# Moving loads, table splits, index splits and the count between and inside the passes of a graph kernel

### What is the reference?

```python
# first network: one pass over the edges, sum by row
x_j = node_features[col]                                    # gather 16 features by edge
m = einsum('ei,ej,ijh->eh', x_j, edge_attr_8, W_msg_tp) * norm
m = silu(m) @ W_msg_lin * norm
agg = segment_sum(m, row, num_segments=n_nodes)
u = einsum('ni,nh,ihk->nk', node_features, agg, W_upd_tp) * norm
x = layernorm(x + node_features + silu(u) @ W_upd_lin * norm)
# second network: three passes over the edges, mean by dst
for Wn, bn, Wr, b in layers:
    w = relu(edge_attr_16 @ Wn + bn).reshape(E, 16, 16)
    msg = einsum('ei,eio->eo', h[src], w)
    cnt = segment_sum(ones, dst)
    h = segment_sum(msg, dst) / maximum(cnt, 1)[:, None] + h @ Wr + b
out = layernorm(x + h)
```

### What does the change do?

- The edge features of the first network are loaded in two transfers: groups 0 to 2 at the start, the rest inside the first round.
- The sixteen transfers of constants and weights ("late") are issued after the rounds of the first pass instead of before them.
- At the start VectorE copies the weights of the rows and splits the table before it makes the first columns.
- The split of the destination indices moves from ahead of the update's products to behind them; its scratch is a part of `prod` instead of `onehot`. GpSimd clears the one-hots.
- TensorE reads the layer's weights in place; the copies `w_now`, `bdr_now` and `br_now` go away. ScalarE splits the table ahead of the copies of the rows and of its table load, and TensorE issues the first group's weights ahead of its wait for the table parts.
- In the second pass the count is closed ahead of the last group's scatter, and the reciprocals stand ahead of the wait for that scatter.

```diff
+EA0_FIRST = 3 * G * F_EDGE0
...
-        bdr_now = sb("bdr_now", [P, P])
-        br_now = sb("br_now", [P, 1])
-        w_now = sb("w_now", [KROWS, FF], bf16)
+        dst_tmp = prod[:, 1, 0:TILES].bitcast(i32)
...
-            sp.dma_start(ea0_all[:], ea0).then_inc(S["ea0_in"], 16)
+            sp.dma_start(ea0_all[:, 0:EA0_FIRST], ea0[:, 0:EA0_FIRST]).then_inc(S["ea0_first_in"], 16)
...
             sp.dma_start(ys[:], ea1[:, 0:CH1]).then_inc(S["ys_in"], 16)
+            def first_round(i, start=False):
+                sp.wait_ge(S["cols_made"], i + 1)
+                load_hi(i + 1)
+                for b in range(2):
+                    sp.wait_ge(S["x_mask_done"], upto(i * 2 + b, 1, 1))
+                    load_lo(i + 1, b, 1)
+                if start:
+                    sp.dma_start(ea0_all[:, EA0_FIRST:], ea0[:, EA0_FIRST:]).then_inc(S["ea0_in"], 16)
+                store_columns(i + 1)
+                sp.wait_ge(S["y_sub2"], i + 1)
+                store_parts(parts1, yh[:], ym[:], yl[:], i, CH1, S["y_out"])
+                sp.dma_start(ys[:], ea1[:, bass.ds(i * CH1 + CH1, CH1)]).then_inc(S["ys_in"], 16)
+            first_round(0, start=True)
+            with sp.Fori(0, ROUNDS - 1) as i:
+                first_round(i + 1)
             sp.wait_ge(S["lane_zeroed"], 1)
             for dst, src in late:
                 sp.dma_start(dst, src).then_inc(S["loads_late"], 16)
-            with sp.Fori(0, ROUNDS) as i:
...
+            pool.wait_ge(S["pass_done"], 1)
+            nc.gpsimd.memset(onehot[:], 0.0).then_inc(S["matrix_zeroed"], 1)
...
             dve.sem_inc(S["hi_src_ready"], 1)
-            make_columns(0)
-            dve.wait_ge(S["x_n_in"], 16)
-            table_parts(1)
-            nc.vector.tensor_tensor(x2_n[:], tab_n[:], tab_n[:], ALU.add).then_inc(S["x2_ready"], 1)
             dve.wait_ge(S["w_y_in"], 16)
             nc.vector.tensor_copy(w_y[:]..., w_y_raw...).then_inc(S["w_y_ready"], 1)
+            dve.wait_ge(S["x_n_in"], 16)
+            table_parts(1)
+            make_columns(0)
+            nc.vector.tensor_tensor(x2_n[:], tab_n[:], tab_n[:], ALU.add).then_inc(S["x2_ready"], 1)
...
             split_weights(0, LAYERS * FF, 0)
-            dve.wait_ge(S["pass_done"], 1)
-            split_hi("dst", STEP, AT_MATCH)
-            nc.vector.memset(onehot[:], 0.0).then_inc(S["hi_dst_ready"], 1)
+            dve.sem_inc(S["weights_split"], 1)
...                                      # behind the eight products of the update
+            dve.wait_ge(S["pass_done"], 1)
+            split_hi("dst", dst_tmp, STEP, AT_MATCH)
+            dve.sem_inc(S["hi_dst_ready"], 1)
...                                      # VectorE, the three layers
                 table_parts(l + 2)
+                dve.wait_ge(S["x1_ready"], 1)
                 mask_src(l * GROUPS + GROUPS, l * ROUNDS + ROUNDS, 0)
...
                 spread_group(end, 1)
-                dve.wait_ge(S["scat_done"], upto(end, 1, 1))
                 if l == 0:
                     dve.wait_ge(S["counted"], 1)
...
                     dve.wait_ge(S["rc_chain"], 3)
+                dve.wait_ge(S["scat_done"], upto(end, 1, 1))
                 nc.vector.tensor_tensor(y_t[:], acc[:, 0:HI], rc_t[:], ALU.mult).then_inc(S["scaled"], 1)
...                                      # ScalarE, first pass
             def first_group(g, u, b, behind=True, ahead=True):
+                if b == 0 and behind:
+                    act.wait_ge(S["ea0_in"], 16)
...
-            act.wait_ge(S["ea0_in"], 16)
+            act.wait_ge(S["ea0_first_in"], 16)
...                                      # ScalarE, the three layers
-                act.wait_ge(S["h_ready"], l + 1)
-                nc.scalar.activation(w_now[:], wpart[:, l * FF:(l + 1) * FF], ACT.Copy)
-                nc.scalar.activation(bdr_now[:], bdr[:, l, :], ACT.Copy)
-                nc.scalar.activation(br_now[:], br[:, l:l + 1], ACT.Copy).then_inc(S["w_copied"], 1)
+                if l == 0:
+                    copy_rows(h_t, S["h_ready"])
                 act.wait_ge(S["tab_sub1"], l + 2)
                 nc.scalar.activation(tab_parts[:, 1, :], tab_rest[:], ACT.Copy).then_inc(S["tab_mid"], 1)
+                if l == 0:
+                    copy_rows(x1_t, S["x1_ready"])
+                    nc.scalar.preload_act_table(ACT.Abs_reciprocal_sqrt)
+                    act.wait_ge(S["hi_dst_ready"], 1)
+                    act.wait_ge(S["matrix_zeroed"], 1)
...                                      # TensorE, scatter and the three layers
+                    if end:
+                        clear(q0[:, 0:HI], False).then_inc(S["counted"], 1)
                 for n in range(3):
+                    if k == 1 and end and n == 2:
+                        pe.wait_ge(S["rc_chain"], 1)
+                        nc.tensor.matmul(w_ps[1][:, 0:HI], lane_rows[:], counts[:], start=True, stop=True).then_inc(S["cnt_mm"], 1)
...
-                weights(g0, u0, 0)
+                weights(g0, u0, 0, k)
+                pe.wait_ge(S["parts_ready"], k + 1)
                 fetch(g0, u0, 0)
...
             for l in range(LAYERS):
-                pe.wait_ge(S["w_copied"], l + 1)
-                pe.wait_ge(S["parts_ready"], l + 2)
+                pe.wait_ge(S["weights_split"], 1)
                 edge_pass(l + 1)
```

More of the change, by code:

```diff
@@ L180, in gnn_kernel @@
         mask_ps = q1[:].bitcast(bf16)[:, 0:2 * LO * G].rearrange("p (b c) -> p b c", b=2)
-        names = """ea0_in count_masked counted lane_zeroed loads_late bdt_in iota_in idx_src_in idx_dst_in zeroed prep prod_done red_done
+        names = """ea0_in ea0_first_in count_masked counted lane_zeroed loads_late bdt_in iota_in idx_src_in idx_dst_in zeroed prep prod_done red_done
             silu_done s_ready oh_dve oh_act dist_done w_done  scat_done   y_mm x_in
             y_copied y_written ys_in y_high y_sub1 y_mid y_sub2 y_out table_written
-            w_copied pass_done agg_ready aggn_mm aggn_ready tp_mm tp_prod tp_red
+            weights_split matrix_zeroed x1_ready pass_done agg_ready aggn_mm aggn_ready tp_mm tp_prod tp_red
             us_ready us_tr ust_ready upd_mm y_ready mean_mm d_ready sq_ready var_mm std_ready
@@ L259, in _ @@
             sp.dma_start(ys[:], ea1[:, 0:CH1]).then_inc(S["ys_in"], 16)
-            sp.wait_ge(S["lane_zeroed"], 1)
-            for dst, src in late:
-                sp.dma_start(dst, src).then_inc(S["loads_late"], 16)
-            with sp.Fori(0, ROUNDS) as i:
+            def first_round(i, start=False):
                 sp.wait_ge(S["cols_made"], i + 1)
@@ L275, in _ @@
                 sp.dma_start(ys[:], ea1[:, bass.ds(i * CH1 + CH1, CH1)]).then_inc(S["ys_in"], 16)
+            first_round(0, start=True)
+            with sp.Fori(0, ROUNDS - 1) as i:
+                first_round(i + 1)
+            sp.wait_ge(S["lane_zeroed"], 1)
+            for dst, src in late:
+                sp.dma_start(dst, src).then_inc(S["loads_late"], 16)
             sp.wait_ge(S["prod_done"], upto(GROUPS - 1, 2, 2))
@@ L402, in mask_x, with split_hi @@
                     in1=w_ps[0][:, b * 512:b * 512 + N_FETCH[b] * P].rearrange("p (t e) -> p t e", e=P), op0=ALU.is_equal, op1=ALU.mult).then_inc(S["x_mask_done"], 1)
-            def split_hi(k, step, at_match):
-                link(nc.vector.tensor_scalar(tmp_i[:], idx[k][:, 0:TILES], 3, None, ALU.arith_shift_right))
-                link(nc.vector.tensor_copy(hi_f[:], tmp_i[:]))
+            def split_hi(k, tmp, step, at_match):
+                link(nc.vector.tensor_scalar(tmp, idx[k][:, 0:TILES], 3, None, ALU.arith_shift_right))
+                link(nc.vector.tensor_copy(hi_f[:], tmp))
                 link(nc.vector.tensor_scalar(neg_hi[:], hi_f[:], -step, at_match, ALU.mult, ALU.add))
             dve.wait_ge(S["idx_src_in"], 16)
-            split_hi("src", 1.0, 0.0)
+            split_hi("src", tmp_i, 1.0, 0.0)
             dve.wait_ge(S["idx_dst_in"], 16)
@@ L667, in _ @@
                 dve.wait_ge(S["root_mm"], l + 1)
-                nc.vector.scalar_tensor_tensor(out=h_t[:], in0=w_ps[0][:, 0:HI], scalar=br_now[:], in1=y_t[:],
+                nc.vector.scalar_tensor_tensor(out=h_t[:], in0=w_ps[0][:, 0:HI], scalar=br[:, l:l + 1], in1=y_t[:],
                                                op0=ALU.add, op1=ALU.add).then_inc(S["h_ready"], 1)
@@ L782, in _, with copy_rows @@
             act.dma_start(table.rearrange("(p n) f -> p (n f)", n=32), tab_n[:]).then_inc(S["table_written"], 16)
[L785 to L791, removed]
+            def copy_rows(to, done):
+                act.wait_ge(S["rows_tr"], 1)
+                nc.scalar.activation(to[:].rearrange("q (p c) -> q c p", c=4),
+                                     q1[:, 0:HI].rearrange("q (c p) -> q c p", c=4), ACT.Copy).then_inc(done, 1)
             def matches(g, local, b):
@@ L858, in _, with weights @@
                 last.then_inc(S["y_mm"], 1)
-            def weights(g, u, b):
```

(8 more changed lines are left out.)

### What did one profiled run look like?

How to read it: one execution, slowest core, us unless ns; L and a number is a source line. 1 busy time by engine, 2 the same in 40 slices (tenths; PEclk the granted TensorE clock), 3 DMA queues, 4 the chain that set the end, 5 groups by cost and what they waited for, 6 DMA issues and landing times.

```text
span 3129.3 us, 71535 instructions
## 1 busy us (share of the span) xinstructions
PE 2756.2 (88%) x18947; PEld 2211.8 (71%) x18947; DVE 2939.9 (94%) x5278; ACT 2097.4 (67%) x4546; POOL 2247.0 (72%) x2359
## 2 busy tenths in 40 slices
PE   4888887778699999999989999999997999999998
PEld 3666666666477777777767777777776777777776
DVE  5899999999799999999979999999997999999998
ACT  4888888888366666666646666666665666666665
POOL 4777777777277777777747777777775777777774
PEclk7999999999889999999989999999998999999999
DMA  7554444444222232323223232222222322323221
GB/s 171 130 131 136 132 134 134 132 132 132 63 68 69 66 71 66 72 66 71 66 49 72 66 71 66 71 66 68 70 60 62 71 67 66 72 66 71 67 66 45
DMA packets 262920, 262.28 MB, mean 84 GB/s; under 512 B 60712, under 2 KB 185048, under 8 KB 262628
## 3 DMA queue, kind: packets, MB, share of 16 engines
q1 hardware_dynamic: 186836, 205.94, 21.8%
q0 software_dynamic: 75488, 54.16, 11.9%
q10 hardware_dynamic: 560, 1.81, 0.2%
HBM read 219.51 MB, written 42.15 MB: 84 GB/s over the span
## 4 chain that ended last, share of the span: by engine, by line
DVE 42%; issue 22%; DVEq 5%; PE 2%; ACT 2%; DMA 0%; POOL 0%; ACTq 0%
DVE prod L441 17%; DVE msg L476 11%; DVE spread L511 8%; DVE x_masked L530 1%; ACT parts L725 1%; DVE rest L482 1%; DVE q L501 1%; PE acc L929 1%; DVEq L438 1%; DVEq L435 1%; DVEq L501 1%; DVEq L509 1%; DVEq L648 0%; DVE parts L488 0%; DVEq L526 0%
## 5 line engine op out<-in xcount | busy, mean ns | idle before, releaser
L311 POOL DMA_INDIRECT xg<-node_table,idx_src x1764 | 1668.5, 946 | 636.8 <-issue 525.1
L929 PE MATMUL acc<-onehot,spread 128*128 128x392 bf16 x9408 | 1655.3, 333 | 77.4 <-DVE spread L511 76.5
L798 ACT ACTIVATE onehot<-iota,neg_hi 128x392 uint8<-128x392 f16 x2352 | 1239.6, 612 | 643.6 <-PE acc L929 643.6
L929 PEld LDWEIGHTS acc<-onehot,spread 128*128 128x128 bf16 x9408 | 1339.9, 146 | 330.9 <-DVE spread L511 89.7
L476 DVE TENSOR_REDUCE msg<-prod 128x128 f32<-128x2048 f32 (+1 forms) x392 | 788.6, 2012 | 0.1
L511 DVE TENSOR_TENSOR spread<-q,parts 128x1024 bf16<-128x1024 bf16 x1176 | 736.6, 681 | 0.2 <-ACT parts L720 0.2
L441 DVE SCALAR_TENSOR_TENSOR prod<-w_ps,xg 128x512 f32<-128x512 f32 x1176 | 727.6, 680 | 6.0 <-DMA xg<-node_table,idx_src 5.6
L311 POOL DMA_INDIRECT yg<-y_table,idx_dst x588 | 576.4, 980 | 217.0 <-issue 176.2
L868 PE MATMUL w_ps<-w_now,ea 112*128 112x256 bf16 x2352 | 364.0, 279 | 135.6 <-DVE prod L441 125.7
L881 PE MATMUL cnt<-cols_now,tab_parts 98*128 98x256 bf16 x3528 | 443.6, 276 | 2.3 <-ACT xg L804 2.3
L881 PEld LDWEIGHTS cnt<-cols_now,tab_parts 98*128 98x128 bf16 x3528 | 348.1, 99 | 67.8 <-issue 2.7
(11 more groups left out here) (125 smaller groups left out, 1165.7 us busy)
## 6 DMA issues: line engine op xcount, KB each, us to landing
cols_now<-one_hot_columns SPq DMA_DIRECT2D x294, 196.0 KB
ea<-edge_parts SPq DMA_DIRECT2D x294, 192.0 KB
xg<-node_table,idx_src POOLq DMA_INDIRECT x1764
lo_all<-lo_rows SPq DMA_DIRECT2D x394, 64.0 KB
one_hot_columns<-cols_new SPq DMA_DIRECT2D x50, 392.0 KB
hi_all<-hi_rows SPq DMA_DIRECT2D x50, 196.0 KB
yg<-y_table,idx_dst POOLq DMA_INDIRECT x588
edge_parts<-yh SPq DMA_DIRECT2D x147, 64.0 KB
```

Source lines behind the costliest of these rows:

```text
L311: pool.indirect_dma_start(out=to[:, b, t * width:(t + 1) * width], out_offset=None, in_=rows, in_offset=bass.IndirectOffsetOnAxis(ap=idx[w ...
L798: ins = nc.scalar.activation(high_byte[:, b, t], iota[:], ACT.Abs_reciprocal_sqrt, scale=STEP, bias=neg_hi[:, bass.ds(local * G + t, 1)])
L929: last = nc.tensor.matmul(acc[:, 0:HI], columns_of[:, :, t], onehot[:, b, t, :], start=False, stop=end and n == 2 and t == G - 1)
```

### How fast was the old version?

| what | before |
|---|---|
| median of three runs | 3125.47 us |
| the profiled execution: time | 3131.39 us |
| the profiled execution: span | 3129.3 us |
| mean granted clock | 0.97 |
| VectorE busy | 2939.9 us (94%) |
| TensorE busy | 2756.2 us (88%) |
| GpSimd busy | 2247.0 us (72%) |
| ScalarE busy | 2097.4 us (67%) |
| first pass, first products to last gather | 51.8 to 796.6 us |
| between first and second pass, last scatter to first products | 809.2 to 861.9 us |
| second pass, first products to end of scatter | 861.9 to 1603.1 us |

### What was expected?

The prediction took GpSimd's chain of gathers to bound the passes. Start 9, between passes 0, early count 2.4 and pass starts 2 summed to 13.4 us saved, so 3112 us, 8 times in 10 between 3102 and 3121.

### Did it help?

About level: a run takes 0.22% less time than it did.

The changed kernel takes 3114.94 us (median of 20 runs, 3111.86 to 3121.09) against 3121.44 us for the kernel before in the same jobs (20 runs, 3119.34 to 3126.38). The ratio is 0.9978, with a 95% interval of 0.9971 to 0.9984: faster by 0.22%, some 6.5 us.

A forecast was written before the change was run, and what follows sets the result against it.

The forecast's parts named there:

- The early count: Second pass: about half of the 4.83 us between the count's copy and the scaling leaves the path, some 2.4 us.
- The start: First pass's start: without the late loads, first products near 36 us, nearly all of 12 us saved, 3 kept back: 9.
- Between first and second pass: Before the update's products: index split and clearing leave the path, later weight load and split take it back: zero, give or take 4.
- the 5.3 us won: Between first and second pass: the 5.3 us filled by index split and clearing, from operand ready (814.98) to products' start (820.28).
- The starts of passes: Parts and weights ahead of the fetch bring TensorE forward about 2 us; counted 1 us for second pass, half for each other.
- premise that gathers bound all passes: All passes: GpSimd's chain of gathers sets the pace; starting gathers sooner or keeping them going moves the end.
- way to a slower kernel: Late loads and weights land some 15 us late, startup stall stays: about 3132 us; slower by over 0.2% had chance 0.05.

### Why was the prediction right in direction and twice too large?

The kernel took 3114.94 us and the forecast was 3112, within its range, but that flatters it. The forecast took 13.4 us off 3125.47 us. In the longer comparison the kernel before took 3121.44 us, so the gain timed was 6.5 us. That the end time came close is partly luck: the kernel before was timed 4 us lower, and a start of the second pass that gave about 5 us where 1 was forecast made up for part of a start of the kernel that gave next to nothing where 9 were.

The main cause of the measured gain is the new order at the start of the second pass: ScalarE begins to split the node table before it copies the row tables and loads its function table, and TensorE issues the first group's weights ahead of its wait for the parts of that table. With that order alone put back, the kernel took 0.9995 of the time before (0.9986 to 1.0004) instead of 0.9978 (0.9971 to 0.9984): about 5 us of the gain. The early count is the likely second piece, about 2.5 us, though its size is not clear of the noise. The new loads and order of the start, tried alone, gave 0.9997 (0.9988 to 1.0006), and everything else alone gave 0.9980 (0.9971 to 0.9989).

Step by step:

- **The start, forecast at 9 us, was the step that failed.** The forecast said that nearly all of GpSimd's stall of 12.05 us in the gathers would go with the late loads, and kept back 3 us for the 3 MB of features that now land in the same stretch. That price was mis-sized. The load took 16.8 us to land; VectorE waited 7.59 us for gathers issued beside it and 4.75 us for columns queued behind it, and GpSimd stood idle for 3.33 and 6.65 us. With that load left out, the kernel was 7 us faster (0.9955 of the time before, 0.9942 to 0.9969). The stall was for the most part not removed but put behind another load. A gain that was not forecast, the first gather 4.3 us earlier, was met by one loss behind the pass: with the new loads and order of the start alone, the weights that are now loaded late held the update's products back to 14.0 us behind the pass instead of 11.1.
- **Between first and second pass, forecast at zero, the size was right and the reason half of it.** The products came 11.3 us behind the pass instead of 11.1. The forecast blamed the late loads for taking back the 5.3 us won. They do delay the operand of VectorE's product: TensorE waited for the update's weights, loaded behind them, until 3.3 us behind the pass, and the operand was ready 10.7 us behind it instead of 5.8. But with the loads left early and the rest of the change made, the products still came 9.6 us behind the pass, and with VectorE instead of GpSimd clearing the one-hots in that kernel, 6.2 us. GpSimd's clearing of 5.3 to 5.6 us held one VectorE instruction for 3.5 to 4.7 us. In the changed kernel both costs end together: VectorE was free at 813.1 us and its operand ready at 812.8, so that undoing one alone there would probably show little; no run tried it. The Trainium skill, in "SBUF — State Buffer", section "SBUF: two separate sides", says that VectorE and GpSimd share a pair of ports under "an exclusive lock, not a bandwidth split". The trace agrees: the held instruction lasted until 0.14 us after the clearing and did not merely run slower, while two instructions of another kind ran beside the clearing at their usual 1.39 us for the two.
- **The early count, forecast at 2.4 us, fits the forecast:** 2.4 us in the traces (from the last scatter to the next gather 12.4 us instead of 14.8) and about 2.5 us by times with the count put back. But the intervals of those times overlap (0.9986, 0.9977 to 0.9995, against 0.9978, 0.9971 to 0.9984), and with the count back the whole second pass was only 1.0 us longer, so the size stays open.
- **The starts of passes, forecast at 1 us for the second pass and half a microsecond for each other, failed both ways.** The forecast held that gathers pace these starts, by a row in which products waited 2.05 us for gathers. That row is from the third pass. At the start of the second, VectorE had waited 5.26 us for TensorE's fetch, and the next products followed without a wait for gathers. With the old order put back the second pass took 759.7 us from its first gather to that of the third instead of 755.1, so this start gained about 5 us; the third pass, where the row belongs, gained nothing (751.8 us against 752.0).
- **The forecast's premise that gathers bound all passes was too broad.** Between its first products and its end, VectorE in the second pass of the kernel before waited for other engines for about 4 us in 740, none of it for gathers; what starts VectorE sooner moved the end, until the products waited for the gather itself, as they do now. The chain of waits of the kernel before gave GpSimd 0% and VectorE 42%, and the forecast had passed over that line.
- **The forecast's way to a slower kernel** (late loads landing some 15 us after they were needed, about 3132 us in all) did not happen: in the changed kernel VectorE waited 2.14 us for the late weights and TensorE 2.94 us for the update's. Its other half, that the features' second load leaves the stall at the start as it was, came nearly true.

What stays open is how much sooner the first pass ends. The profiled execution of the kernel before was 7 us or more above the medians of its runs, and that of the changed kernel 1.4 us, so the traces show 15.2 us where times show 6.5. With the old loads the first pass ended at 809.2, 809.7 and 804.3 us in three profiles, with the new ones (the features loaded in full) at 802.0, 800.1, 806.1 and 802.3. The first two of the old ones are from executions 4 us and more above their medians; the third, and the new ones at 800.1 and 802.3, from executions 1 to 2 us below theirs. By these three the new loads end the pass some 2 to 4 us sooner, an estimate from one profile each, and the wait for the late weights behind it takes 2 to 3 us back.

### What carries over to other kernels?

Moving a large load away from a stall is a gain only if it lands where nothing waits: see what will be queued behind it and beside it in its new place, and count its whole time to landing, not a part. A wait read at the start of one pass is not that of another pass; look up the row of the very pass. When an idle engine takes over work, look at which instructions of its neighbour run at that time, and whether they keep their length.

### What did the runs show of the hardware that was not expected?

- In five kernels a GpSimd clearing of 128x6272 bf16 (5.32 to 5.56 us) held one VectorE instruction to its end: 4.97, 3.94, 4.98, 5.28 and 4.98 us, where such instructions take 0.45 (TENSOR_SCALAR) or 0.56 us (CAST). Two SCALAR_TENSOR_TENSOR instructions beside it were not held (1.39 us for the two, beside the clearing and away from it).
- The same clearing took VectorE 2.67 us in the kernel before, where it ran as 3136 uint32. The Trainium skill, in "VectorE: DVE Perf Modes", section "Zero memsets can be issued as uint32 (trn2)", states this form for the Vector engine; the trace agrees. GpSimd's ran as 6272 bf16 and took 5.33 us, twice the time.
- One load of 3040 KB on SyncE's queue delayed gathers that GpSimd issued on another queue: products waited 7.59 us for them beside that load, and 3.52 us at the same place without it.
